# Rows of both batch halves in one DMA, and a second tile for the logits, in a scan kernel with a router behind it

## The edit

Each DMA of XR, X2d, YA and LGd takes the rows of a batch of both halves: four a block (or a part) in place of eight. LGS is two tiles, used by even and odd blocks, each with a semaphore; the copy into one waits for the stores of the blocks up to the one before the last. The counts that are waited for are halved.

```diff
-        LGS = sb("LGS", [80, 2, 8])
+        LGS = sb("LGS", [80, 2, 2, 8])
...
-        s_xr, s_x2d, s_ya, s_lgd = sem("xr"), sem("x2d"), sem("ya"), sem("lgd")
+        s_xr, s_x2d, s_ya = sem("xr"), sem("x2d"), sem("ya")
+        s_lgd = [sem("lgd0"), sem("lgd1")]
...
-        def lg_done(j):
-
-            return 16 * 8 * sum(len(parts(k)) for k in range(j))
+        def lg_written(eng, j):
+
+            for k in (j - 1, j):
+                if ok(k):
+                    eng.wait_ge(s_lgd[k % 2], 16 * 4 * sum(len(parts(m)) for m in range(k % 2, k + 1, 2)))
 
         def lg_out(eng, j):
 
             eng.wait_ge(s_lgs, j + 1)
-            for g in range(2):
-                for b in range(4):
-                    for l, h, r in parts(j):
-                        eng.dma_start(LGd[l % 128:l % 128 + h - l, 8 * (l // 128) + 4 * g + b, :],
-                                      LGS[20 * b + r:20 * b + r + h - l, g, :]).then_inc(s_lgd, 16)
+            for b in range(4):
+                for l, h, r in parts(j):
+                    eng.dma_start(LGd[l % 128:l % 128 + h - l, 8 * (l // 128) + b:8 * (l // 128) + b + 5:4, :],
+                                  LGS[20 * b + r:20 * b + r + h - l, j % 2]).then_inc(s_lgd[j % 2], 16)
...
                         for to, done in ((X2d, s_x2d), (YA, s_ya)):
-                            for g in range(2):
-                                for b in range(4):
-                                    r0 = LP * (4 * g + b) + T * j
-                                    eng.dma_start(to[r0:r0 + T, :], VV[20 * b:20 * b + 20, g, :]).then_inc(done, 16)
+                            for b in range(4):
+                                eng.dma_start(to.rearrange("(g b r) n -> b r g n", g=2, b=4)[b, T * j:T * j + T],
+                                              VV[20 * b:20 * b + 20]).then_inc(done, 16)
...
-                        for g in range(2):
-                            for b in range(4):
-                                eng.dma_start(XR[20 * b:20 * b + 20, g, :],
-                                              d["xp"][4 * g + b, T * i:T * i + T, :]).then_inc(s_xr, 16)
-            eng.wait_ge(s_x2d, 128 * NB)
-            eng.wait_ge(s_ya, 128 * NB)
+                        for b in range(4):
+                            eng.dma_start(XR[20 * b:20 * b + 20],
+                                          d["xp"].rearrange("(g b) r n -> b r g n", g=2)[b, T * i:T * i + T]
+                                          ).then_inc(s_xr, 16)
+            eng.wait_ge(s_x2d, 64 * NB)
+            eng.wait_ge(s_ya, 64 * NB)
...
                         eng.wait_ge(s_lg, j + 1)
-                        if j > 0:
-                            eng.wait_ge(s_lgd, lg_done(j))
-                        eng.tensor_copy(LGS[:].rearrange("p a b -> p (a b)"), PA[0:80, 320:336]).then_inc(s_lgs, 1)
+                        if j > 1:
+                            lg_written(eng, j - 2)
+                        eng.tensor_copy(LGS[:, j % 2].rearrange("p a b -> p (a b)"), PA[0:80, 320:336]).then_inc(s_lgs, 1)
```

More of the change, by code:

```diff
@@ L320, in sync_program @@
                         j = (128 * EARLY - 1 + 10) // T
-                        eng.wait_ge(s_lgd, lg_done(j + 1))
+                        lg_written(eng, j)
                         eng.wait_ge(s_gt, 2 * NB)
@@ L523, in scalar_program @@
             lg_out(eng, NB - 1)
-            eng.wait_ge(s_lgd, lg_done(NB))
+            lg_written(eng, NB - 1)
         def vector_program(eng):
@@ L677, in vector_program @@
                         eng.wait_ge(s_op, j + 1)
-                        eng.wait_ge(s_xr, 128 * (j + 1))
+                        eng.wait_ge(s_xr, 64 * (j + 1))
                         if j > 0:
-                            eng.wait_ge(s_x2d, 128 * j)
-                            eng.wait_ge(s_ya, 128 * j)
+                            eng.wait_ge(s_x2d, 64 * j)
+                            eng.wait_ge(s_ya, 64 * j)
                             eng.wait_ge(s_tr, j)
```

## The computation

```python
# x [8, 1024, 256]; a state-space layer, then a mixture of 8 experts, each with residual and layernorm
def step(h, inp):                                    # 1024 steps, h [8, 512, 16]
    dA_t, dB_t, x_t, C_t, t = inp
    h = h * dA_t + dB_t * x_t[:, :, None]
    nrm = jnp.sqrt(jnp.sum(h * h, axis=(1, 2), keepdims=True))
    h = jnp.where(t % 10 == 0, h * jnp.minimum(20.0 / (nrm + 1e-08), 1.0), h)
    y = jnp.einsum('bdn,bn->bd', h, C_t) + D_param * x_t
    return (h, y)
...
x_out = x_ssm * (gate * jax.nn.sigmoid(gate)) @ W_out.T
x = _layernorm(x + (x + scale * x_out))              # rows kept: X2d, and YA for the experts' sums
logits = xf @ w_router                               # xf: the rows of x, 8 logits each
gate, eidx = jax.lax.top_k(jax.nn.softmax(logits), 2)
...                                                  # capacity 768, two matmuls an expert, sum of both choices
x = _layernorm(x + y)
```

## The kernel as it stood

| | |
|---|---|
| median of 3 runs | 2801.81 us (2800.17 to 2802.32) |
| profiled execution, its time / its span | 2802.11 us / 2800.3 us |
| busy: PE, DVE, ACT, POOL | 2600.3, 2397.1, 2245.5, 2132.0 us |
| DMA issues XR, X2d, YA | 416 each, 20.0 KB |
| DMA issues of logits | 344 of 0.6 KB, the rest in smaller parts |
| SyncE's logit issues of one block at 1032.35 us | x16, 6.23 us |
| SyncE's X2d and YA issues of that block | x8 each, 2.91 and 2.95 us |
| last scan block ends, second phase opens | about 2317 us, 2343.8 us |

### Profiler output for the unedited kernel

The page is one execution under the profiler, slowest core; times in us unless marked ns, Lnnn a source line. Parts: engine busy times, 40 slices in busy tenths (PEclk is TensorE's granted clock), DMA queues, the critical chain, the costliest instruction groups (busy, mean ns, idle before and its releaser), DMA issues. The chain is left out here.

```text
span 2800.3 us, 51635 instructions
## 1 busy us (share of the span) xinstructions
PE 2600.3 (93%) x16812; PEld 2389.7 (85%) x16812; DVE 2397.1 (86%) x3391; ACT 2245.5 (80%) x5074; POOL 2132.0 (76%) x2237
## 2 busy tenths in 40 slices
PE   5899999999999999999999999999999975899992
PEld 4899999999999999999999999999999974677762
DVE  2899999999999999999999999999999996221224
ACT  5899999999999999999999999999999961111113
POOL 0788888888888888888888888888888882434324
PEclk9899999999999999999999999999999987999996
DMA  1222222222222222222222222222222222134226
GB/s 61 69 73 81 72 79 84 74 79 80 69 82 75 80 80 75 79 76 76 83 74 80 73 79 81 73 81 79 77 77 71 80 77 92 41 99 101 62 49 251
DMA packets 154261, 225.74 MB, mean 81 GB/s; under 512 B 46344, under 2 KB 93192, under 8 KB 152840
## 3 DMA queue, kind: packets, MB, share of 16 engines
q1 hardware_dynamic: 131496, 188.99, 22.4%
q0 software_dynamic: 9216, 12.59, 2.6%
q10 hardware_dynamic: 13280, 20.86, 2.2%
HBM read 189.27 MB, written 33.05 MB: 79 GB/s over the span
## 5 line engine op out<-in xcount | busy, mean ns | idle before, releaser
L791 POOL TENSOR_TENSOR H<-H,CB 128x640 f32<-128x640 f32 (+1 forms) x832 | 1216.1, 1476 | 201.8 <-DVE H L609 201.7
L609 DVE TENSOR_TENSOR_SCAN H<-DA,PM 128x704 f32<-128x704 f32 (+1 forms) x832 | 1309.4, 1594 | 0.0
L513 ACT ACTIVATE DA<-DT,SM 128x160 f32<-128x160 f32 (+1 forms) x3328 | 1107.1, 421 | 1.6 <-POOL DT L753 0.3
L814 PE MATMUL YB<-H,ID 128*128 128x160 f32 (+1 forms) x6656 | 1042.7, 309 | 0.0
L814 PEld LDWEIGHTS YB<-H,ID 128*128 128x128 f32 x6656 | 981.1, 191 | 15.9 <-issue 11.2
L578 DVE TENSOR_TENSOR PM<-PM,BB 128x640 f32<-128x640 f32 (+1 forms) x832 | 673.6, 810 | 1.1 <-DMA BB<-Bd 1.1
L376 ACT ACTIVATE DA<-DA 128x2560 f32<-128x2560 f32 (+1 forms) x206 | 477.7, 2319 | 1.7
L820 PE MATMUL PAZ<-XN,RB 128*128 128x160 f32 x1664 | 255.8, 308 | 1.9 <-DVE VV L683 1.8
L830 PEld LDWEIGHTS PAZ<-XB,CD 128*128 128x128 f32 x1664 | 237.5, 188 | 16.8
L764 POOL TENSOR_TENSOR FC<-SN,HALF 128x4 f32<-128x4 f32 x206 | 232.8, 1130 | 21.3 <-DVE SN L616 7.2
L839 PE MATMUL PAZ<-XC,RB 128*128 128x160 f32 x1664 | 243.0, 299 | 3.9 <-DVE XC L644 3.9
(11 more groups left out here) (157 smaller groups left out, 2814.9 us busy)
## 6 DMA issues: line engine op xcount, KB each, us to landing
BB<-Bd SPq DMA_DIRECT2D x208, 320.0 KB, 3.5
CB<-Cd SPq DMA_DIRECT2D x208, 320.0 KB, 3.3
W<-in_w ACTq DMA_DIRECT2D x16, 1024.0 KB, 8.3
XT<-in_xT SPq DMA_DIRECT2D x52, 160.0 KB, 2.2
XR<-in_xp SPq DMA_DIRECT2D x416, 20.0 KB
X2d<-VV SPq DMA_DIRECT2D x416, 20.0 KB
YA<-VV SPq DMA_DIRECT2D x416, 20.0 KB
HI<-YA SPq DMA_DIRECT2D x6, 1024.0 KB, 10.0
```

The source lines that it names most:

```text
L513: eng.activation(DA[:, c0 + k0:c0 + k1, :, a, m, 1:11].rearrange("p c b t -> p b c t"), DT[:, j % 2, a].rearrange("p b (c t) -> p b c t", ...
L609: eng.tensor_tensor_scan(H[:, q % 3, u, 0:n], decays(c, g)[:, u], DBX(u)[:, 0:n], 0.0, ALU.mult, ALU.add).then_inc(s_scan, 1)
L791: eng.tensor_tensor(h, h, cb, ALU.mult).then_inc(s_hc, 1)
L814: mm = eng.matmul(yv, ID[:], hv[:, :, :, n, 0:w], start=False, stop=n == 15)
```

## Measured

New time over old: 0.9978, so close to no change.

The changed kernel takes 2795.66 us (median of 19 runs, 2794.15 to 2797.14) against 2801.89 us for the kernel before (19 runs, 2799.87 to 2804.52): ratio 0.9978, 95% interval [0.9971, 0.9985], 6.2 us less. The traced execution took 2795.66 us with a span of 2793.6 us, 6.7 us less than the span before. Lines of the kernel after are one or two higher in number than before.

A forecast was written before the change was run, and what follows sets the result against it. VectorE was taken to bound the scans (499.12 of 500 us busy) and queues the end of the phase; 2801.8 - 5.9 gives 2795.9, and a few tenths from late broadcasts 2795.6 us, range 2792.5 to 2799.

The forecast's parts named there:

- The main mechanism: End of the first phase: fewer DMA issues let the next phase open near 2337.8 us instead of 2343.77, 5.9 us.
- what the second logit tile gives: Last LGS copy: waits only for its matmuls, not 3.91 us for logit stores; moves from 2336.82 to about 2335.7 us.
- the scans: The 52 scan blocks: no gain beyond about 1 us; the odd late broadcast counted as another few tenths.
- what the second phase loses: Routing behind the opening: a plain chain that passes the 5.9 us on whole, so no loss.
- The feared rival: Scans: larger DMAs make BB broadcasts late, 0.15 us for each of 52 blocks, 8 us: 2804 us; chance of slower 0.04.

The follow-up runs named there:

- a later series: The changed kernel run once more, unchanged, beside the same with one LGS tile, against the kernel before: 2795.83 us against 2801.3, ratio 0.9979.

## Looking back

### Why the prediction held, and where a step of it failed

The prediction was 2795.6 us (2792.5 to 2799); the change measured 2795.66 us, 6.2 us under the kernel before. The main mechanism was right. One step failed (what the second logit tile gives), one term was too small (the scans), another was put at nothing (what the second phase loses), and the last two cancelled by luck.

The main cause is the end of the first phase. There VectorE has run out of scans, and the next phase opens only when the last stores of rows and logits, issued one by one from SyncE's and ScalarE's queues, have landed. (VV is the tile of finished rows, X2d and YA the two DRAM tensors that it is stored to, LGS the tile of the router's logits; the opening is the first DMA of the second phase.) Joining both batch halves in one DMA halves those issues. The stretch from the last but one VV write to the opening took 32.64 us before and 26.73 after: 5.91 us, with the same work on every engine. With only the last two blocks' rows and last three blocks' logits joined the stretch was 27.25 us and the kernel 2797.17 us against 2801.07 (interval of the ratio 0.9976 to 0.9994); with all others joined and these not, 31.96 us and 2801.46 us, no measurable gain.

- Said: an issue costs the same whatever its size, so a DMA over both halves costs one issue. Held at the end of the phase: eight issues of 20 KB took 2.9 to 3.3 us (one group 4.4) and four of 40 KB 1.5 us; ScalarE's eight took 3.63 and its four 1.82 us. In the scans most groups of logit issues halved too (2.96 to 1.49 us), but not all: near 771 us 16 took 6.56 us and the eight in their place 4.25. The Trainium skill says in "DMA: Bandwidth & Descriptors", section "Rules for kernel authors", that small transfers should be joined, since under 64 KB one mostly pays overhead; the trace agrees for the issuing queue, with 0.36 to 0.41 us an issue on SyncE at 20 KB and 0.37 at 40 KB.
- Said: the stores of YA land some 4 us earlier, so the 1.5 us wait of the last VV write for them goes. Held: it was 1.50 us and is none. The 4 us were too few: counted from the last VV write but one, the last of these issues ended 6.16 us sooner, which gave nothing more, as the wait was only 1.50 us.
- Said: the opening follows ScalarE's last logit issue by 1.5 us and comes 5.9 us sooner. Held: 1.67 us, and 5.91. SyncE's last issue ended 0.29 us before ScalarE's, so that ScalarE's stores landed last is likely and not shown.
- Said: the last copy of logits comes about 1.1 us sooner because a second tile spares it the wait for stores. (Its own figures, 2335.7 less the 1.5 us, give 2334.2 and not the 2334.3 us that it states.) The time was right, the reason wrong, and this is the step that failed. With one tile and joined stores the copy starts just as early, after the same 2.79 us wait for TensorE, and the stretch is 26.70 us; that kernel took 2796.25 us beside 2795.83 for the change. With two tiles and the stores apart the copy comes early too, but SyncE's stores still set the opening: 32.53 us and 2801.86 us against 2801.07. With the stores joined, four of them had already landed when the copy could run; the second tile added nothing.
- Said: from the 52 scan blocks no more than about 1 us, in the sum a few tenths. The kind of event was right, a late broadcast, and the size too small: a block with 16 logit issues kept SyncE's queue until 784.79 us, so that a broadcast of BB (320 KB, an input of VectorE's multiply) whose buffer had been free since 774.20 went out at 784.89 and made VectorE wait 1.15 us; with the queue half as long the blocks around it took 43.22 us instead of 44.48, 1.26 us. The wait is in all three kernels whose scans have separate DMAs (1.15 to 1.5 us) and in none of those where they are joined. The feared rival, broadcasts late behind larger DMAs, did not show: after the change VectorE waits for no broadcast of BB.
- Said: the second phase passes the gain on whole. Not quite: it took 0.55 us more in the trace after, and with about 7.2 us of waiting gone from the first phase the median fell by 6.2 us, in a later series by 5.5. Over seven traces of the change or a part of it this stretch was 456.7 to 459.2 us. Part of that comes with the execution: two traces of one and the same new kernel differ by 2.10 us in it, 0.32 ahead of the router's 256 matmuls, 1.12 in them (30.95 and 32.07 us, at a granted clock of 0.93 and 0.89) and 0.66 behind them. That it is all so is not shown: with everything but the end's DMAs joined the first phase had 1.94 us less waiting, yet the median of 11 runs lay 0.4 us above the kernel before. In the sum this loss of about 1 us made up for the underrated 1 us in the scans; that the forecast landed within 0.1 us is luck.

The Trainium skill, "TensorE: Matmul & The Clock Gate", section "Part 1: The HAM clock gate", has two clock states, 1.2 GHz when idle and 2.4 GHz when busy. The traces agree: in one trace of the new kernel 0.50 is granted over the nearly idle 20 us behind the opening, and 1.00 in the scans.

### What to carry to other kernels

Where a phase ends in stores that the next one must wait for, count the issues between the last value and the opening and multiply by the time of one issue (0.37 us on SyncE, 0.45 on ScalarE here): joining them is worth about that product for the issues saved on the queue that ends last, until another queue ends last, and nothing on the other. Here 12 issues fewer brought SyncE's last one 4.83 us nearer to the last VV write and the opening 4.38 us, as ScalarE's queue then ended last. Before adding a buffer to end a wait, look whether the same change already lets the wait end sooner than the next one in line; here a 3.91 us wait was worth nothing by its own buffer. A queue that keeps up on average can still be late in one block that has twice the issues: look for the single wait, not the share, and find which DMA the waiting instruction reads, which need not be the last one issued.

### What was not expected of the hardware

With the kernel unchanged, the granted clock over a nearly idle stretch of 20 us (TensorE busy 3.64 and 3.78 us of it) was 0.59 in one execution and 0.50 in another, over the 256 matmuls behind it 0.93 and 0.89, and the time from the opening to the end of the span 457.08 and 459.18 us. A difference of 2 us in one trace of this kernel is thus no sign of a better or worse kernel; the opening counted from the start of the last VV but one repeated within 0.04 us over four traces, two of the new kernel and two of the same with one logit tile (26.70 to 26.74). A DMA of 320 KB, issued in the same way, landed 3.6 us after its issue in one block of the kernel before and 5.1 us after it in another.
